# Diagonal blocks of B by a bitwise and of 32-bit words instead of bf16 products

## What was changed

The bf16 entries of B for two neighbouring states are taken as one 32-bit word, and `diag` is written as words. A mask of 128x128 words, all ones on the diagonal and zero elsewhere, is made once from the identity at the start; a word of B and the mask go through a bitwise and. One operation covers two pairs of states, 256 words, where one product covered one pair, 256 elements; a call of `diagonal` has four operations in place of eight.

```diff
+    mask = keep("mask", [128, 128], I32)
...
+        ve.wait_ge(s_ident, 1)
+        ve.tensor_scalar_mul(mask[:, :], ident[:, :], -1.0)
         ve.wait_ge(s_con, 64)
...
         def diagonal(ch, q):
             ve.wait_ge(s_dveev, DVE_ORD["bt", ch])
-            if ch == 0:
-                ve.wait_ge(s_ident, 1)
-            else:
+            if ch > 0:
                 ve.wait_ge(s_uy, u_value((ch * SL - N + 4 * q + 2) // 2))
-            for i in range(2):
-                dst = diag[:, :].rearrange("t (b q j n) -> t b q j n", b=4, q=8, n=2)[
-                    :, :, 2 * q + i, :, :]
-                col = BT[:, :].rearrange("t (b q n) -> t b q n", b=4, n=2)[
-                    :, :, 2 * q + i, :]
-                for b in range(4):
-                    o = ve.tensor_tensor(
-                        dst[:, b, :, :], ident[:, :].unsqueeze(2).to_broadcast([128, 128, 2]),
-                        col[:, b, :].unsqueeze(1).to_broadcast([128, 128, 2]), ALU.mult)
+            dst = diag[:, :].bitcast(I32).rearrange("t (b r j) -> t b r j", b=4, r=8)[
+                :, :, 2 * q:2 * q + 2, :]
+            col = BT[:, :].bitcast(I32).rearrange("t (b r) -> t b r", b=4)[
+                :, :, 2 * q:2 * q + 2]
+            for b in range(4):
+                ve.tensor_tensor(
+                    dst[:, b, :, :], mask[:, :].unsqueeze(1).to_broadcast([128, 2, 128]),
+                    col[:, b, :].unsqueeze(2).to_broadcast([128, 2, 128]), ALU.bitwise_and)
             ve.drain().then_inc(s_diag, 1)
```

More of the change, by code:

```diff
@@ L12 @@
 FP8 = mybir.dt.float8e4
+I32 = mybir.dt.int32
 ALU = mybir.AluOpType
```

## The computation

```python
B_mat = jnp.einsum('bld,nd->bln', x_ssm, W_B)
dt = jax.nn.softplus(jnp.einsum('bld,ed->ble', x_ssm, W_dt) + b_dt)
def step(h, inp):
    dt_t, B_t, C_t, x_t = inp
    A_bar = jnp.exp(jnp.minimum(dt_t[..., None] * A, 20.0))
    B_bar = dt_t[..., None] * B_t[:, None, :]
    h = A_bar * h + B_bar * x_t[..., None]
    y_t = jnp.einsum('bdn,bn->bd', h, C_t)
    return (h, y_t)
...
y = (y + x_ssm * D) * jax.nn.silu(z)
out = jnp.einsum('ble,de->bld', y, W_out) * jax.nn.sigmoid(output_gate)
```

## Where the time went without the edit

| | |
|---|---|
| time, median of 3 runs | 2662.97 us (2659.57 to 2665.46) |
| profiled execution, time | 2655.28 us |
| its span, slowest core (core 2) | 2653.7 us |
| busy: TensorE, VectorE, ScalarE, GpSimd | 1900.4, 1898.1, 1462.2, 1312.9 us |
| chain that ended last | PE 36%, DMA 20%, DVE 16%, ACT 9%, issue 8% |
| its part on the scans / on the products into `diag` | 9% / 1% |
| products into `diag` | 128, of 398 to 1381 ns, median 414 |

### One profiled run, no edit

The page is one execution under the profiler, slowest core; times in us unless marked ns, Lnnn a source line. Parts: engine busy times, 40 slices in busy tenths (PEclk is TensorE's granted clock), DMA queues, the critical chain, the costliest instruction groups (busy, mean ns, idle before and its releaser), DMA issues.

```text
span 2653.7 us, 33520 instructions; the slowest of 8 cores (2630.6 to 2653.7 us)
## 1 busy us (share of the span) xinstructions
PE 1900.4 (72%) x8640; PEld 881.1 (33%) x8790; DVE 1898.1 (72%) x2111; ACT 1462.2 (55%) x2413; POOL 1312.9 (49%) x1117
## 2 busy tenths in 40 slices
PE   0625566655568787766977799859775998695997
PEld 0212232222233343323433344424332444242443
DVE  1327577876887877884888988957988889793541
ACT  0327687876753698765443676654344766340530
POOL 1026465654665645444665655646566655680000
PEclk9857788787798999877998999979887999798999
DMA  8388999999855575687565422384553223847576
GB/s 162 87 204 231 240 256 232 270 228 220 237 172 164 174 206 180 199 211 212 173 202 169 144 72 70 98 204 144 180 176 95 72 72 93 192 162 223 174 201 195
DMA packets 419689, 464.02 MB, mean 175 GB/s; under 512 B 283440, under 2 KB 328880, under 8 KB 418992
## 3 DMA queue, kind: packets, MB, share of 16 engines
q1 hardware_dynamic: 416448, 440.76, 58.0%
q0 software_dynamic: 3056, 21.10, 5.3%
HBM read 365.31 MB, written 100.79 MB: 176 GB/s over the span
## 4 chain that ended last, share of the span: by engine, by line
PE 36%; DMA 20%; DVE 16%; ACT 9%; issue 8%; SPq 7%; DVEq 4%; POOL 1%; ACTq 0%; POOLq 0%
PE ps L1380 11%; DVE H_t L1273 9%; PE ps L1401 7%; PE ps L1341 4%; PE ps L1390 4%; DMA w_s<-wv 4%; PE u_ps L1427 4%; DMA xt<-x 3%; PE y_ps L1412 3%; PE ps L1354 3%; SPq L780 3%; ACT a_t L953 3%; DMA xn_s<-nb 2%; DMA q_s<-gu 2%; DVE diag L1239 1%
## 5 line engine op out<-in xcount | busy, mean ns | idle before, releaser
L920 POOL TENSOR_TENSOR hc<-H_t,Cb 128x512 bf16<-128x512 f32 x1024 | 1223.3, 1199 | 909.7 <-DVE H_t L1273 901.7
L1273 DVE TENSOR_TENSOR_SCAN H_t<-a_t,h_state,u_ps 128x512 f32<-128x512 f32 x1024 | 1250.7, 1262 | 139.4 <-PE u_ps L1427 99.9
L953 ACT ACTIVATE a_t<-dtb,A_all 128x512 f32<-128x512 bf16 x1024 | 680.0, 712 | 184.8 <-DVE H_t L1273 184.1
L1427 PE MATMUL u_ps<-diag,wT 128*128 128x256 bf16 x2048 | 337.9, 292 | 384.2 <-DVE H_t L1273 372.7
L1380 PE MATMUL ps<-wF,xqF 128*128 128x512 fp8e4 x2048 | 486.1, 392 | 56.8 <-ACT gu L999 49.2
L1412 PE MATMUL y_ps<-hc,ident 128*128 128x512 bf16 x938 | 311.3, 409 | 131.4 <-POOL hc L920 73.2
L1427 PEld LDWEIGHTS u_ps<-diag,wT 128*128 128x128 bf16 x2048 | 197.6, 102 | 588.6 <-issue 499.7
L947 ACT COPY h_state<-H_t 128x2 f32<-128x2 f32 x384 | 72.1, 188 | 453.1 <-DVE H_t L1273 451.8
L1380 PEld LDWEIGHTS ps<-wF,xqF 128*128 128x128 bf16 x2048 | 204.2, 101 | 295.1 <-issue 93.6
L1341 PE MATMUL ps<-xs,wF 128*128 128x512 bf16 x998 | 263.1, 416 | 5.0 <-ACT xs L983 1.1
L1354 PE MATMUL ps<-xnF,wI 128*128 128x512 bf16 x744 | 221.2, 449 | 61.3 <-DMA wI<-win_s 36.7
(11 more groups left out here) (89 smaller groups left out, 1282.8 us busy)
## 6 DMA issues: line engine op xcount, KB each, us to landing
wF<-wq_s SPq DMA_DIRECT2D x144, 512.0 KB, 3.8
wF<-wdt_s SPq DMA_DIRECT2D x64, 512.0 KB, 4.7
pf<-w_g SPq DMA_DIRECT2D x64, 512.0 KB, 7.7
pf<-w_u SPq DMA_DIRECT2D x64, 512.0 KB, 8.1
wF<-wout_s SPq DMA_DIRECT2D x64, 512.0 KB, 4.4
wI<-win_s SPq DMA_DIRECT2D x112, 256.0 KB, 5.2
xt<-w_d SPq DMA_DIRECT2D x43, 512.0 KB, 5.4
q_s<-gu SPq DMA_DIRECT2D x16, 1024.0 KB, 7.8
```

Source lines behind the costliest of these rows:

```text
L920: gp.tensor_tensor(blk(hc, t % RC), blk(H_t, t % RH), blk(Cb, t % N), ALU.mult).then_inc(s_hc, 1)
L953: sc.activation(blk(a_t, tau % RA), blk(dtb, k % 3), ACTF.Exp, scale=A_all[:, tau % SL:tau % SL + 1]).then_inc(s_exp, 1)
L1273: ve.tensor_tensor_scan(blk(H_t, tau % RH), blk(a_t, tau % RA), u_tile(tau), h_state[:, at:at + 1], ALU.mult, ALU.add).then_inc(s_scan, 1)
L1427: m = te.matmul(u_ps[:, at:at + 256], blk(wT[k % 3], b, 128), diag[:, dg:dg + 256], start=True, stop=True)
```

## Timing with the edit

Change in run time: -0.58%.

The changed kernel took 2652.7 us, the median of 6 runs; the kernel before 2665.18 us, the median of 6. The ratio is 0.9942, with a 95% interval of 0.9919 to 0.9965: faster by 0.58%, about 15.5 us (9 to 22 us). In some executions of every kernel, here two of the changed kernel's six (2750 and 2754 us), one die or both have a lower TensorE clock, 0.80 in place of 0.87; those are left out of all ratios here, and a kernel with too few others has no ratio.

A forecast was written before the change was run, and what follows sets the result against it. VectorE was taken to set the pace at the three chunk boundaries (busy 37.94 of 39 us); 13.9 us plus up to 2.8, less an unsized loss, made 16 us gained: likeliest 2647 us, 8 times in 10 between 2633 and 2660.

The forecast's parts named there:

- A word at the pace of an element: In each diagonal call, a 32-bit word takes as long as an element now: a call loses 4 x 0.346 = 1.39 us.
- Ten calls on the chain, 13.9 us: Four diagonal calls at the first chunk boundary, three at each later one, on the chain of waits: 13.9 us saved.
- Chunk 0, up to 2.8 us: The second chunk-zero call, among scans at 122 us, and the one after it give up to 2.8 us more.
- The wait for GpSimd: Boundary calls take 0.95 to 1.8 us more, one product behind GpSimd; if words avoid it, ten calls give some 24 us.
- The route to a slower kernel: Each word operation waits 1.38 us behind GpSimd: ten calls add 16 us, giving 2679 us; slower by over 0.2%: 0.08.
- Some is lost again: Behind the boundary, work fed by transfers and TensorE takes up part of the gain; no size given.
- The sum of 16 us: Whole kernel: 16 us gained, from 13.9 us at boundaries, up to 2.8 us for chunk 0, and an unsized loss.
- The mask: One small operation at the start, while VectorE waits for a load; costs nothing.

The follow-up runs named there:

- merged products: The kernel before with a call's eight bf16 products of 256 elements joined to four of 512, as many elements as before: ratio 0.9972 (0.9954 to 0.9990).

## Review

### Why the prediction was right

**The main cause.** The bitwise and handles two bf16 states in one 32-bit word and takes as long for a word as the product took for one bf16 element (419 ns against 414 ns for 256 of them). So VectorE needs half the time for the diagonal blocks, and at the three chunk boundaries (busy 32.44 of 33.5 us at the first) this time comes off the path: the boundary stretches, from the scan ahead of the first of four calls of `diagonal` to the first scan of the next chunk, sum to 82.7 us for 98.7 us before, 16.0 us less, and the kernel took 15.5 us less (ratio 0.9942, interval 9 to 22 us). With the word operations done twice in every call the stretches were back at 33.4 to 34.0 us and the profiled execution at 2675.8 us, where the kernel before took 2675 us on that chip. With as few operations, but on bf16 elements as before, a call lost 0.28 us in place of 1.35.

**A word at the pace of an element: right.** The prediction took 4 x 0.346 = 1.39 us off each call; a call lost 1.35 us at the boundaries (3.80 to 2.45 us) and 1.34 us undisturbed (2.77 to 1.43). The Trainium skill, in "VectorE: DVE Perf Modes", section "What auto-detection actually checks", says that a two-input operation goes at two elements a cycle only if every tensor is 16-bit with step 1 or -1. The traces agree: the product of the dt tile with x, whose tensors all have step 1, takes 0.43 us for 512 elements undisturbed, but the product with the repeated identity took 0.42 us for 256, and 0.68 us for 512 where two products were joined. The Trainium skill names on the same page, in the section "The TRN2 errata — SBUF-src ops pay a fixed extra latency per instruction", the reading of bf16 as 32-bit integers to halve the elements of a copy. The trace agrees for a bitwise and, at half the time; here that was worth it because the bf16 product did not have the doubled pace.

**Ten calls on the chain, 13.9 us: a little low.** The prediction counted only the calls that the chain of waits listed on one core. All twelve at the boundaries paid: 12 x 1.35 = 16.2 us, against 16.0 us by which the stretches fell; what the calls cost was better read from the length of the stretches.

**Chunk 0, up to 2.8 us: not resolved.** The prediction added this for two calls of the first chunk. With words for chunk 0 alone the kernel had a ratio of 0.9988, 3 us, in an interval that holds no change.

**The wait for GpSimd: stays.** The prediction read the 0.95 us that a call takes longer at the boundary as one product standing behind a GpSimd operation, and left open whether the 32-bit form is rid of it, which would have given some 24 us. It is not: the longest operation is 1378 ns as before 1381, and a call still takes 1.0 us more at the boundary than undisturbed. The reading itself holds: over all cores 116 word operations at the boundaries take 1.37 to 1.38 us, the rest at most 0.50, and each of the 116 ends 0.28 to 0.29 us after a GpSimd operation does. The route to a slower kernel, each word operation behind a GpSimd operation of its own, did not open: beside a call GpSimd has one product `hc` under way, beside the first call of a boundary also the product `yb`. So one operation in a call waits, two in a first call, and in two of the 24 first calls none.

**Some is lost again: not resolved for this change.** The prediction let transfers and TensorE behind the boundary take up part of the gain, without a size. The stage between the first two boundaries grew by 4.3 us, and by 5.0 us in a second profile, and stayed where it was in two kernels whose boundaries were as long as before (572.1 us with the words done twice, 571.8 with words for chunk 0 only, 571.6 before). With no blocks made at the boundaries at all the stretches fell by 45 us and the kernel gained only 34 us, so such a return exists. But merged products, which shortened each stretch by 1.1 us only, had that stage 3 us longer too, and the cause was not found.

**The sum of 16 us: the mechanism was right, the closeness partly luck.** It was 13.9 us, up to 2.8 us for chunk 0 and an unsized loss. Two calls too few and a loss that was hardly counted have opposite signs, and the measured 15.5 us are known only to lie between 9 and 22. The likeliest time was put at 2647 us; the four comparable runs took 2642 to 2653.

**The mask: right.** It takes 0.23 us at 1.8 us, and VectorE then waits for a load until 7.6 us (until 8.5 us in the kernel before).

### What to carry to other kernels

Where an operation on 16-bit data only selects or copies bits, ask whether it can run on 32-bit words. Here that halved the time, because the 16-bit form went one element at a time; a repeated operand (step 0) was the sign of that. Compare the operation's duration with that of one of the same kind whose steps are 1. To price such a change, look for the stretches in which the engine is busy nearly all the time, and count every operation there, not only those that the chain of waits of one core passes through. Joining operations without fewer elements brings little: 0.07 us for each one saved here.

### What the runs showed of the hardware that was not expected

VectorE and GpSimd get in each other's way both ways round. In the profile of the changed kernel the first call at the first boundary takes 3.33 us on core 6, where a GpSimd product `hc` runs beside it with 1.18 us and then `yb` with 1.33, but 1.41 us on core 4, where GpSimd's product takes 2.19 us. The timelines of VectorE and GpSimd on core 6:

```profile
722.87 3.33 DVE L1241 TENSOR_TENSOR diag<-mask,BT 128x256 int32<-128x256 int32 x4
...
723.09 1.18 POOL L922 TENSOR_TENSOR hc<-H_t,Cb 128x512 bf16<-128x512 f32 x1 [0.68 <-DVE H_t L1275]
724.24 1.33 POOL L931 TENSOR_TENSOR yb<-ysum,szb 128x512 bf16<-128x512 f32 x1
```

And on core 4:

```profile
720.76 1.41 DVE L1241 TENSOR_TENSOR diag<-mask,BT 128x256 int32<-128x256 int32 x4
...
720.99 2.19 POOL L922 TENSOR_TENSOR hc<-H_t,Cb 128x512 bf16<-128x512 f32 x1 [0.68 <-DVE H_t L1275]
```

GpSimd's product starts beside the first word operation on both cores. On core 6 VectorE stands twice, about 0.96 us each time; on core 4 all four of VectorE's operations pass first, and GpSimd's ends 1.0 us after the last of them, about its own length. The Trainium skill, in "SBUF — State Buffer", section "SBUF: two separate sides", tells of a pair of ports for which a VectorE operation with two SBUF inputs and a GpSimd operation contend, each for its whole length; that one of the two stands for about the other's length agrees. What the wait is worth can be read from this profile. Cores 4 and 5, whose first call waits for nothing, have a first stretch of 26.7 us, the six others, with 1.9 us of waiting in that call, 28.0 us: 1.3 us come back. On core 4 the rest goes to the operation behind the call, which writes `pf` and takes 1.38 us for 0.75 on core 6. No run took GpSimd away beside all the calls, so what that would give in all was not tried.
